# A second Toeplitz buffer, kernel values made one group ahead, and another prologue order in an S4D mixer with a feed-forward

## What was changed

The setup's temporaries are put into one block of memory, and a second Toeplitz buffer lies in the same block once they are dead. TensorE makes the kernel values of groups 0 and 1 before the loop, and in the loop those of group g + 2 behind the `between` of group g; `upper_k` and `lower_k` follow them. GpSimd makes all kernel weights in four operations in place of four for each group. In the prologue the statistics of the last two batches get a variance each, two tiles of normalisation go from GpSimd to ScalarE, VectorE normalises its four tiles after the first products of the coefficients, and the splitting of W comes later.

```diff
@@ load of the Toeplitz matrices (SyncE)
-                if g > 0:
-                    sp.wait_ge(toep_used, g)
+                if g >= 2:
+                    sp.wait_ge(toep_used, g - 1)
+                elif g == 1:
+                    sp.wait_ge(late_done, CARRIES_AT)
+                    sp.wait_ge(out_of_w, 2)
...
-                sp.dma_start(toep.rearrange("s d i k -> s d (i k)"), src).then_inc(toep_in, 16)
+                sp.dma_start(toeps[g % 2].rearrange("s d i k -> s d (i k)"), src).then_inc(toep_in[g % 2], 16)
@@ GpSimd
-            def kernel_weights(g):
-                if g == 0:
-                    pool.wait_ge(late_done, WEIGHTS_AT)
-                if g >= 2:
-                    pool.wait_ge(k_done, g - 1)
+            def kernel_weights():
+
+                pool.wait_ge(norm_pool, POOL_PARTS + B)
+                pool.wait_ge(norm_act, ACT_PARTS)
+                pool.wait_ge(norm_dve, DVE_PARTS)
+                pool.memset(weights, 0.0).then_inc(zeroed, 1)
+                pool.wait_ge(zeroed, 1)
+                pool.wait_ge(late_done, WEIGHTS_AT)
                 for k in range(2):
                     for half in range(2):
-                        tt(weights[:, g % 2, k, half::2, half * J:half * J + J],
-                           mask.unsqueeze(1).broadcast_to([P, HQ, J]),
-                           cw[:, k, g * GQ + half:(g + 1) * GQ:2].unsqueeze(2).broadcast_to([P, HQ, J]),
-                           ALU.mult).then_inc(w_ready, 1)
+                        tt(weights[:, k, half::2, half * J:half * J + J],
+                           mask.unsqueeze(1).broadcast_to([P, Q // 2, J]),
+                           cw[:, k, half:Q:2].unsqueeze(2).broadcast_to([P, Q // 2, J]), ALU.mult).then_inc(w_ready, 1)
...
-            kernel_weights(0)
-            magnitudes(1)
-            kernel_weights(1)
-            for g in range(2, G):
+            kernel_weights()
+            for g in range(1, G):
                 magnitudes(g)
-                kernel_weights(g)
@@ ScalarE
+            normalise(0, SOON)
             trigonometry(0)
-            act.wait_ge(w_turned, 1)
+            for b in (1, 2, 4, 6):
+                normalise(b, SOON)
+            normalise(5, range(2))
+            normalise(7, range(4, C - 1))
+            for i in range(ROUNDS):
+                evacuate(0, i)
+            upper_k(0)
...
+            upper_x(0)
+            trigonometry(1)
+            trigonometry(2)
+            upper_k(1)
+            for g in range(G + 1):
                 if there(g - 1):
                     gelu(g - 1)
-                for i in range(ROUNDS):
                     if there(g + 1):
-                        evacuate(g + 1, i)
-                    if there(g + 1) and i == 0:
                         upper_k(g + 1)
                 if there(g + 1):
+                    for i in range(ROUNDS):
+                        evacuate(g + 1, i)
                     upper_x(g + 1)
-                if g == -1:
-                    trigonometry(1)
-                    trigonometry(2)
-                if g >= 0 and there(g + 3):
+                if there(g + 3):
                     trigonometry(g + 3)
@@ TensorE
+            def turned_states(g):
+                turn(g, 0)
+                for i in range(ROUNDS):
+                    if i < ROUNDS - 1:
+                        turn(g, i + 1)
+                    states(g, i)
...
+            turned_states(0)
+            kernel_values(0)
+            kernel_values(1)
+            for g in range(G):
                 if there(g + 1):
...
+                    turned_states(g + 1)
+                within(g)
+                between(g)
+                if there(g + 2):
+                    kernel_values(g + 2)
@@ VectorE
             tables(0)
-            dve.wait_ge(w_hi, 1)
-            stt(out=sh["wp"][:, 1], in0=ps_w, scalar=W_SCALE, in1=sh["wp"][:, 0], op0=ALU.mult,
-                op1=ALU.subtract).then_inc(out_of_w, 1)
-            normalise(7, range(4))
...
             complex_product(pairs[:, P_, 0], pairs[:, P_, 1], N_, A_)
+            normalise(7, range(4))
...
+            scaled(0)
             lower_k(0)
-            scaled(0)
+            dve.wait_ge(w_hi, 1)
+            stt(out=sh["wp"][:, 1], in0=ps_w, scalar=W_SCALE, in1=sh["wp"][:, 0], op0=ALU.mult,
+                op1=ALU.subtract).then_inc(out_of_w, 1)
             lower_x(0)
             tables(1)
             phases(2)
+            lower_k(1)
             for g in range(G):
                 recurrence(g)
...
                 if there(g + 1):
-                    lower_k(g + 1)
                     scaled(g + 1)
                     lower_x(g + 1)
+                if there(g + 2):
+                    lower_k(g + 2)
```

More of the change, by code:

```diff
@@ L1 @@
+import math
 from contextlib import ExitStack
@@ L48, in mixer @@
     ROUNDS = GQ // 2
-    SEGMENTS = (slice(0, 1), slice(1, 2), slice(2, 4), slice(4, 6), slice(6, 8))
-    SEGMENT_OF = (0, 1, 2, 2, 3, 3, 4, 4)
-    ACT_PARTS, POOL_PARTS, DVE_PARTS = 6, 3, 1
+    SEGMENTS = (slice(0, 1), slice(1, 2), slice(2, 4), slice(4, 6), slice(6, 7), slice(7, 8))
+    SEGMENT_OF = (0, 1, 2, 2, 3, 3, 4, 5)
+    ACT_PARTS, POOL_PARTS, DVE_PARTS = 7, 3, 1
     with ExitStack() as ctx:
@@ L60, in sem, with temp @@
             return ctx.enter_context(nc.semaphore(name))
+        TEMPS = 4480
+        temps = sb("temps", [P, TEMPS])
+        taken = [0]
+        def temp(shape):
+            size = math.prod(shape)
+            at = temps[:, taken[0]:taken[0] + size]
+            taken[0] += size
+            assert taken[0] <= TEMPS
+            names = "abcd"[:len(shape)]
+            if len(shape) == 1:
+                return at
+            return at.rearrange(f"p ({' '.join(names)}) -> p {' '.join(names)}", **dict(zip(names, shape)))
+        raw = temp([2, Q])
+        ex = temp([5, 2, Q])
+        w = temp([19, Q])
+        pairs = temp([8, 2, Q])
+        prod = temp([2, 2, Q])
+        wp_raw = temp([KD, D])
+        b_cols = temp([KD, P])
+        stats = temp([B, C, 6])
         logs = sb("logs", [Q, P + J])
         par = sb("par", [Q, 4, P])
[L64 to L68, removed]
         powers = sb("powers", [P, 8, Q])
@@ L73, in mixer @@
         big = sb("big", [P, B * C * D])
-        stats = sb("stats", [P, B, C, 6])
         small = sb("small", [P, 4, B, C])
@@ L79, in mixer @@
         zeros = sb("zeros", [P, KD, P, 2], F16)
-        wp_raw = sb("wp_raw", [P, KD, D])
         b1_raw = sb("b1_raw", [E * KF, P])
         b_raw = sb("b_raw", [P, KD])
-        b_cols = sb("b_cols", [P, KD, P])
         mag = sb("mag", [P, 2, GQ, P])
@@ L94, in mixer @@
         tin = sb("tin", [P, 2, 2, 2, P])
-        weights = sb("weights", [P, 2, 2, GQ, 2 * J])
         ksb = sb("ksb", [P, P, 2], F16)
@@ L104, in mixer @@
         sprod = big[:, row:row + (C - 1) * D].rearrange("p (h k q c) -> p h k q c", h=2, k=2, q=GQ)
-        toep = big[:, 2 * row:4 * row].bitcast(F16).rearrange("p (d i k) -> p d i k", d=GC, k=2)
+        toeps = [at.bitcast(F16).rearrange("p (d i k) -> p d i k", d=GC, k=2)
+                 for at in (big[:, 2 * row:4 * row], temps[:, 0:2 * row])]
+        weights = big[:, 7 * row:7 * row + 2 * Q * 2 * J].rearrange("p (k q m) -> p k q m", k=2, q=Q)
         xg = big[:, 4 * row:6 * row].bitcast(F16).rearrange("p (s k d c) -> p s k d c", s=2, k=2, d=GC)
@@ L135, in mixer @@
         k_done, k_hi, k_lo, k_stored, toep_in, toep_used = (
-            sem("k_done"), sem("k_hi"), sem("k_lo"), sem("k_stored"), sem("toep_in"), sem("toep_used"))
+            sem("k_done"), sem("k_hi"), sem("k_lo"), sem("k_stored"), [sem("toep_in0"), sem("toep_in1")], sem("toep_used"))
         turned, tin_ready, z_ready, scale_step, rec_step, y_ready, gelu_done = (
@@ L171, in _ @@
                                  allow_slow_non_contiguous=True).then_inc(small_in, 16)
-                    sp.dma_start(wp_raw[:], io["W"].rearrange("(k p) d -> p k d", p=P)).then_inc(w_in, 16)
+                    sp.dma_start(wp_raw, io["W"].rearrange("(k p) d -> p k d", p=P)).then_inc(w_in, 16)
                     sp.dma_start(b1_raw[:], io["b1"].rearrange("e (k p) -> (e k) p", p=P)).then_inc(w_in, 16)
@@ L201, in _ @@
             pool.memset(warm[:], 0.0).then_inc(cst, 1)
-            pool.memset(weights[:], 0.0).then_inc(cst, 1)
-            pool.wait_ge(cst, 6)
+            pool.wait_ge(cst, 5)
             steps = [0]
@@ L263, in _ @@
             do(tt(w[:, 9], t0, t1, ALU.add))
+            reciprocal_root(0)
             pool.wait_ge(decay_ready, 2)
@@ L277, in _ @@
             assert steps[0] == LATE, steps[0]
-            reciprocal_root(0)
             reciprocal_root(1)
@@ L283, in _ @@
             reciprocal_root(3)
+            reciprocal_root(4)
             normalise([(3, c) for c in range(3, C - 1)])
-            reciprocal_root(4)
-            normalise([(5, c) for c in SOON])
+            reciprocal_root(5)
+            normalise([(5, c) for c in range(2, C - 1)])
```

(43 more changed lines are left out.)

## The computation

```python
def mixer(x, log_dt, log_A_real, A_imag, C_real, C_imag, W, b):   # x already layernormed
    dt = exp(log_dt)[:, None]
    A = -exp(log_A_real) + 1j * A_imag
    dtA = A * dt
    Cc = (C_real + 1j * C_imag) * (exp(dtA) - 1.0) / A
    K = 2.0 * einsum('dn,dnl->dl', Cc, exp(dtA[:, :, None] * arange(1024))).real
    y = causal_convolution(x, K)          # per channel, by FFT in the reference
    return gelu(y) @ W.T + b

def ffn(x, w1, b1, w2, b2):               # one batch of 1024 tokens for each of 8 experts
    h = gelu(einsum('etd,edf->etf', tokens, w1) + b1)
    return einsum('etf,efd->etd', h, w2) + b2

x = x + layernorm(mixer(layernorm(x)))
x = x + layernorm(ffn(layernorm(x)))
```

## The kernel as it stood

| what | value |
|---|---|
| time, median of 3 runs (range) | 662.37 us (661.14 to 663.78) |
| time of the profiled execution, and its span | 662.78 us, 661.0 us |
| mean granted TensorE clock | 0.91 of full speed |
| busy share: TensorE, VectorE, ScalarE, GpSimd | 81%, 79%, 61%, 26% |
| Toeplitz load: 8 of 2048 KB, median from issue to landing | 10.2 us each |
| evacuation of a turned table, ScalarE L329, mean | 602 ns |

### Profiler output for the unedited kernel

The page is one execution under the profiler, slowest core; times in us unless marked ns, Lnnn a source line. Parts: engine busy times, 40 slices in busy tenths (PEclk is TensorE's granted clock), DMA queues, the critical chain, the costliest instruction groups (busy, mean ns, idle before and its releaser), DMA issues.

```text
span 661.0 us, 15356 instructions
## 1 busy us (share of the span) xinstructions
PE 535.7 (81%) x6162; PEld 402.8 (61%) x6162; DVE 524.6 (79%) x1217; ACT 400.9 (61%) x661; POOL 169.0 (26%) x234
## 2 busy tenths in 40 slices
PE   3002388777885657999999999999999999999993
PEld 2001276666675424677767777777777777776673
DVE  4989999999993476778888888888888888888443
ACT  2764375666631346766766766767766766767542
POOL 1899443232000022112212211302302212112000
PEclk9555779788896669999999999999999999999997
DMA  7900414454554623303313323222232223100001
GB/s 225 338 2 0 121 39 111 124 131 130 132 147 114 208 95 95 96 1 96 130 40 97 92 77 97 68 101 96 64 103 97 63 99 101 40 5 30 33 33 63
DMA packets 71922, 61.76 MB, mean 93 GB/s; under 512 B 1904, under 2 KB 69680, under 8 KB 71856
## 3 DMA queue, kind: packets, MB, share of 16 engines
q1 hardware_dynamic: 71856, 60.83, 30.5%
HBM read 52.17 MB, written 8.65 MB: 92 GB/s over the span
## 4 chain that ended last, share of the span: by engine, by line
PE 58%; DVE 5%; ACT 2%; POOL 1%; issue 1%; ACTq 0%; POOLq 0%
PE ps_f L1047 25%; PE ps_a L1030 23%; PE ps_z L1009 7%; PE ps_yT L998 2%; PE ps_hT L1019 2%; POOL rstd_c L874 1%; DVE xres L1145 1%; DVE w L1168 1%; DVE stats_c L1149 1%; DVE zproj L1111 1%; DVE yT L1107 0%; ACT hin L908 0%; DVE a L1164 0%; ACT a L925 0%; ACT a L928 0%
## 5 line engine op out<-in xcount | busy, mean ns | idle before, releaser
L1030 PE MATMUL ps_a<-hT,w 128*128 128x512 f16 x768 | 188.3, 382 | 3.8 <-ACT a L928 2.3
L1047 PE MATMUL ps_f<-w,a 128*128 128x256 f16 x1536 | 187.3, 273 | 0.0
L1047 PEld LDWEIGHTS ps_f<-w,a 128*128 128x128 f16 x1536 | 151.3, 98 | 28.3
L925 ACT ACTIVATE a<-ps_a,b_now 128x512 f16<-128x512 f32 x128 | 87.9, 687 | 119.7 <-PE ps_a L1030 119.3
L874 POOL TENSOR_TENSOR rstd_c<-var,minus_half_c 128x4 f32<-128x4 f32 x48 | 63.8, 1330 | 349.2 <-DVE var L1103 349.2
L1164 DVE TENSOR_TENSOR a<-a 128x512 f16<-128x512 f32 x128 | 87.0, 688 | 76.2 <-ACT a L928 75.8
L1030 PEld LDWEIGHTS ps_a<-hT,w 128*128 128x128 f16 x768 | 75.4, 99 | 70.2 <-ACT a L928 2.7
L928 ACT ACTIVATE a<-ps_a,b_now 128x512 f32<-128x512 f32 x128 | 87.2, 681 | 0.7 <-DVE a L1164 0.7
L399 PE MATMUL psT<-constants,tab 128*128 128x128 f32 x96 | 22.0, 370 | 55.1 <-DVE tab L550 40.2
L1009 PE MATMUL ps_z<-wp,yT 128*128 128x256 f16 x384 | 50.6, 285 | 8.8 <-DVE yT L1107 4.7
L399 PEld LDWEIGHTS psT<-constants,tab 128*128 128x128 f32 x96 | 14.2, 184 | 59.6 <-DVE tab L550 40.7
(11 more groups left out here) (170 smaller groups left out, 845.4 us busy)
## 6 DMA issues: line engine op xcount, KB each, us to landing
big<-kpad SPq DMA_DIRECT2D x8, 2048.0 KB, 10.2
w_raw<-in_L_ffn_w_dram SPq DMA_DIRECT2D x16, 1024.0 KB, 5.3
big<-in_L_attn_x_dram SPq DMA_DIRECT2D x8, 1024.0 KB, 11.6
xin<-in_L_attn_x_dram SPq DMA_DIRECT2D x16, 512.0 KB, 5.2
out_dram<-ff SPq DMA_DIRECT2D x16, 512.0 KB, 2.9
b<-in_L_ffn_b_dram SPq DMA_DIRECT2D x8, 128.0 KB, 4.7
kpad<-ksb SPq DMA_DIRECT2D x32, 4.0 KB
local<-in_const_dram SPq DMA_DIRECT2D x1, 290.0 KB, 3.2
```

The costliest lines, as they stand in the source:

```text
L925: act.activation(a16[:, k % 2, 0, f], ps_a[:, f % A_BANKS], ACT.Gelu_apprx_tanh, scale=1.0 / W_SCALE, bias=b)
L1030: last = pe.matmul(ps_a[:, f % A_BANKS], w1[:, k // 2, wk, h, f * P:(f + 1) * P], hT[:, k % 2, xk, h].rearrange("p t n -> p (t n)"), start ...
L1047: last = pe.matmul(ps_f[:, r, t], a16[:, k % 2, ak, f, tokens], w2[:, k // 2, wk, f], start=(t == 0 and f == 0 and n == 0), stop=(t == 1 a ...
```

## On the chip

New time over old: 1.0215, so slower.

The changed kernel takes 676.89 us (median of 4 runs, 674.35 to 679.65) against 662.80 us for the kernel before beside it: a ratio of 1.0215, 95% interval 1.0188 to 1.0243. Its profiled execution took 674.98 us with a span of 673.2 us. The feed-forward's first instruction on TensorE starts at 231.18 us in place of 217.31, so 13.9 us were lost in the mixer; from there to the end of the span it is 442.0 us against 443.7.

The account below looks back on a forecast made before the run. VectorE was taken to bound the mixer's loop, the Toeplitz load only its end. Terms -6.6 (end) + 5.4 (loop stalls) + 3.0 (before the loop) - 1.8 (prologue) = 0.0 us: no change, 661.8 us, range 655.5 to 666.5.

Parts of the forecast that it names:

- VectorE bounds the mixer: Mixer's loop: VectorE sets the time, with no idle time from 53 to 204 us; only at the end the Toeplitz load.
- `lower_k` in its new place hangs it on ScalarE: VectorE's loop: the lower half of the kernel values, now last, waits for the upper half behind the group's GELU on ScalarE.
- The wait before the loop: Before the loop: group 1's lower half waits for a whole trigonometry and an upper half, costing 3.0 us.
- The prologue: Before the loop: gives back the normalisation's 2.5 us wait less 0.7 for an added variance, saving 1.8 us.
- the normalisation's wait of 2.5 us: Prologue: this wait was to go entirely, giving back 2.5 us.
- The new wait in each of groups 1 to 4: VectorE's loop: a stall of about 1.3 us per group that still has a trigonometry with table loads, 5.2 us together.
- the term of 5.4 us for these waits: VectorE's loop: new stalls for the upper half, 5.2 us in groups 1 to 4 and 0.2 in group 0.
- The gain at the end: Mixer's end: between follows the last recurrence directly, ending at 207.6 or about 0.8 later, not 214.9; saves some 6.6 us.
- The wait of 7 us for the last load: Mixer's end: the last within's 6.98 us wait for its Toeplitz DMA goes, with two buffers and kernel values a group ahead.
- The rival in the prediction: Before the feed-forward: TensorE idles less, keeps its clock, runs within and later products at full rate; about 657 us; faster: 0.33.

## Afterwards

### Why the prediction was wrong

The forecast was no change, 661.8 us with a range of 655.5 to 666.5; the kernel took 676.89 us, 2.15% slower than before (interval 1.9 to 2.4%). The main cause is that the change put `lower_k`, which waits for ScalarE's `upper_k` and so for the GELU and the `between` of the group, at the end of each of VectorE's loop bodies, with the next recurrence behind it: VectorE, which had run without idle time, now waits 23.3 us there. With `lower_k` alone put back behind the phases the kernel took 658.09 us, 0.59% faster than the kernel before, and the waits were gone. The second cause came with the second buffer: loads that ran beside TensorE's matmuls and lengthened those waits.

What was right. That VectorE bounds the mixer, and that `lower_k` in its new place hangs it on ScalarE. The wait before the loop was forecast at 3.0 us and measured 3.16. The prologue was to give back 1.8 us and gave 1.6, in part by luck: the normalisation's wait of 2.5 us was to go and fell by only 1.1. The new wait in each of groups 1 to 4 was forecast at 1.3 us from ScalarE's own queue: phases, then a trigonometry with two table loads, then the GELU and the upper half. That is nearly the size it has when nothing else is late: with one Toeplitz buffer in the changed kernel the waits of these groups were 1.1 to 2.4 us, together 6.5 where 5.2 were forecast, and the loop's period was 18.94 us, 1.3 more than the 17.6 of groups 1 to 3 before.

The step that failed is the term of 5.4 us for these waits, 0.2 in group 0 and 1.3 in each of groups 1 to 4: they measured 20.2 us in groups 0 to 5. The term took the GELU's time from the kernel before, and with it TensorE's durations there, with between at 3.8 us and, in group 1, ready 3.8 us before ScalarE wants it; it put at nothing what the loads, started earlier by the second buffer, would do to TensorE. With one buffer the same waits were 6.9 us, so some 13 of the 20.2 came with the gaps. In the changed kernel the six periods from group 0 to group 5 were together 17.5 us longer (less than the waits, since VectorE's own work in them got some 2.7 us shorter); before the loop 1.75 us were lost, at the end 5.1 gained, in group 6 0.2, and in the feed-forward 1.7, which makes the 12.2 us between the two spans. In groups 0, 1, 2 and 5 between came later than ScalarE, so the GELU waited for it; in groups 3 and 4 it did not, and the waits of 1.98 and 2.66 us are near the 1.97 and 2.39 measured with the loads of groups 2 to 7 left out. Group 1 shows how a gap lengthens the wait (timeline of the changed kernel, all engines):

```profile
111.59 2.35 DVE L581 TENSOR_TENSOR tab<-trig,mag 128x1024 f32<-128x1024 f32 x2
...
115.64 1.08 DVE L596 TENSOR_TENSOR big<-psZ,dd 128x896 f32<-128x896 f32 x1
...
121.39 0.20 ACT L411 ACTIVATE warm<-warm 128x1 f32<-128x1 f32 x1
...
123.03 2.06 ACT L334 ACTIVATE xn<-psY 128x512 f32<-128x512 f32 x4 [1.44 <-PE psY L486]
124.95 0.35 ACT L355 ACTIVATE ksb<-psK 128x128 f16<-128x128 f32 x1
```

The recurrence has ended at 111.6 us, and ScalarE is ready for the GELU at 121.6. But within stopped for 2.00 us at 113.3, and the between behind it took 7.09 us and ended at 123.0, so the GELU starts 1.44 us late and VectorE waits 2.64 us in place of 1.3. In groups 0 and 2 the same happens with 2.77 and 3.19 us gaps, and the waits are 4.38 and 5.13 us. In group 5, which has no trigonometry, no wait was forecast, and 3.41 us came: VectorE is free earlier there, and TensorE's chain sets the end.

The gaps come with the Toeplitz loads, and the second buffer moved the loads onto within and between. With two buffers a load starts as soon as its kernel values are stored and, where `lower_k` stands last, runs while within and between of the group before do: that of group 2 was issued at 107.4 us in place of 113.9. With one buffer it waits for the end of that within. In the changed kernel with only the second buffer undone no gap was left in within or between, and it took 666.93 us, 10 us less. With the loads of groups 2 to 7 left out, which changes their results, it took 667.59 us, and the gaps from group 1 on were gone too. The two causes act together. With both undone the kernel took 660.93 us, so the second buffer costs 1.5% where `lower_k` stands last and saves 0.25%, at the edge of the noise, where it is at its old place. With one buffer, so without gaps, the place of `lower_k` costs about 6 us (666.93 against 660.93); with two it costs about 19 (676.89 against 658.09). Putting `lower_k` back also starts the loads later against TensorE's matmuls, and no gap over 0.36 us is left in within or between. So no run has those gaps without VectorE's wait behind them, and how far they would cost time by themselves stays open.

The gain at the end was over-sized by a little. The wait of 7 us for the last load went as forecast, and between ends 6.0 us behind the last recurrence in place of 11.1: 5.1 us saved where 6.6 were forecast. By the trace a gap of 2.26 us in the between of group 6, which the GELU before the last within waits for, and a slow within of 5.00 us came in its way; no run tests this.

The rival in the prediction was that TensorE would idle less at the mixer's end, keep its clock, and run the last within and the products behind it at full rate, for about 657 us. The last within did not: it took 5.00 us at a granted clock of 0.54 of full, against 4.66 us at 0.59 before. The feed-forward was 1.7 us shorter, with a clock of 0.83 in its first 20 us in place of 0.67, which is the rival's direction but a small part of its size; that the clock made it is not shown. In the loop the clock went the other way: it was granted at 0.66 to 0.86 of full in groups 0 to 5, where the kernel before had 0.76 to 0.99.

### What to carry to other kernels

When work is moved ahead on one engine, look at where its short successor stands in the queue of the engine that bounds the loop: an instruction of 0.3 us that waits for another engine's end of the group turns slack into a wait in each round. Such a wait must be priced with the producer's worst round, not with the durations it had while it had slack. A second buffer lets a transfer start earlier, and so also decides what the transfer runs beside; its value has to be read together with what then waits for the engine that is disturbed.

### What the runs showed of the hardware

With a Toeplitz load of 2 MB in flight TensorE can stop in the middle of a run of matmuls that wait for nothing, for 1.4 to 3.2 us; where no load ran, the largest such gap in the mixer's loop was 0.4 us. A load does not always do this: in the kernel before and in the changed kernel with one buffer, loads ran beside TensorE's work in every group, and the largest gap was 0.43 us. In the changed kernel the gaps lie 381 or 382 matmuls apart, at another place of the loop each time, except for one pair with 509 between them. The distance fits a piece of the instruction stream: the profile lists an instruction queue (q8) that moved 0.79 MB in 48 packets, 16.5 KB each, and TensorE's 6162 matmuls and 6162 weight loads, divided by 48, are 257 instructions a packet. The Trainium skill ("Runtime: NRT & Kernel Launch", Instruction fetch mechanics) says that an engine's instructions are refilled by DMA in blocks of 16 KiB, 256 instructions, and that the cost of crossing a block is mostly hidden. As an estimate from that, 128 matmuls with their weight loads make a block, so 382 is about three blocks; if the gaps are such crossings, the cost was not hidden here while a load ran. That the gap is a late refill is argued from these counts and not shown: no run made the instruction stream shorter.

Behind a gap the granted clock could fall to the lower of its two levels, 2.4 and 1.2 GHz. Behind the 2.00 us in which TensorE stood still at 113.3 us it was 0.50 of full from 115.9 to 123.0 us; behind the gap of 1.45 us in group 3 it was 1.00 from 159.2 to 162.9 us, and between took 3.81 us there. From 113 to 123 us, gap included, it averaged 0.62, against 0.96 in the like stretch of the kernel with one buffer, where TensorE had no gap (busy times by stretch; columns: stretch and length, busy us and instructions of PE, PEld, DVE, ACT and POOL, then the granted clock, the DMA share and GB/s; the changed kernel first).

```profile
113.00:123.00 10.00, 8.00 (x153) 7.69 (x153) 9.56 (x11) 5.77 (x8) 4.03 (x7) 0.62 0.34 89
```

```profile
105.00:115.00 10.00, 9.84 (x327) 8.96 (x326) 9.62 (x17) 5.26 (x6) 4.03 (x7) 0.96 0.39 109
```

At the lower clock 128 small matmuls (32 rows by 56 columns, float32) took 7.09 us in place of 3.79, so the gap of 2.00 us put off the end of what stood behind it by 5.3.
